# A two-layer graph network on one core: layer 0 takes three of 64 row tiles per octet from SBUF instead of from HBM

## The chip, the core and the metric

The kernel runs on one core of a Trainium2 chip. The core has five engines that run side by side and wait for each other by semaphores: TensorE (PE, with its weight loads as PEld), VectorE (DVE), ScalarE (ACT), GpSimd (POOL) and SyncE (SP), and 16 DMA engines that they issue transfers to. Times are microseconds on the device. Three timed runs before the change took 3937.28 to 3951.39 us, with a median of 3945.28 us.

## What is computed

Two rounds of message passing over 12500 nodes of 128 features and 200000 edges, sorted by their target node `dst`:

```python
h = relu(layernorm(x))                       # layer 0
msg = h[src] * (edge_attr_6 @ W_rbf.T)
agg = segment_sum(msg, dst)
x = x + silu(agg @ W1.T + b1) @ W2.T + b2
h = relu(layernorm(x))                       # layer 1
msg = silu(concat(h[src], h[dst], edge_attr_16) @ W1 + b1) @ W2 + b2
agg = segment_sum(msg, dst)
out = x + h + silu(concat(h, agg) @ W3 + b3) @ W4 + b4
```

## The kernel before, in words

**Tiles.** A tile is 128 edges, one to a partition; a chunk is eight tiles (1024 edges), a group is four chunks, an octet is two groups. The edges make 196 chunks: octets 0 to 23 and a last group of four (`LAST`), whose last chunk has 320 edges. The nodes are 25 blocks of 4 x 125. Since the edges are sorted by target, the targets of a chunk lie in a window of 112 nodes.

**A chunk in layer 0.** GpSimd gathers eight tiles of rows h[src] from `h_table` in HBM, one indirect DMA per tile (L572), into slot r of a ring of four (`gath`). TensorE multiplies the rbf features by W_rbf (`products`, L1222, with 6 rows of features) into PSUM. VectorE multiplies the gathered rows by that (`mix`, L1010), builds the one-hot matrix of the next chunk (`build_onehot`, L988 and L994), and TensorE sums the messages per window node (`sum_messages`, L1246). ScalarE copies the sums out (`copy_sums`, L666), TensorE applies W1 (`project`, L1261), VectorE adds that into `acc` at the window's place (`add_window`, L1036).

TensorE's order in a step for chunk c: project c-1, sum c, products c+1. VectorE's: mix c, one-hot c+1, window c-1. The products of c+1 need the PSUM that mix c has read, and sum c needs mix c, so sum, products and mix form a loop. GpSimd may be up to four chunks ahead: the node numbers of chunk c+4 are loaded by SP (L446, with the rbf features at L449) once chunk c is summed, and the gather waits for those numbers.

**Chunks 0 to 7** (octet 0) of layer 0 are gathered from x itself while h is still being made, and normalised on their own. Their features, gathers and numbers share the buffer `early_rows`. SP issues their loads, those of the weights, and then a store of zeros to `b_table` (L434), for which VectorE waits ahead of its first step. For octets 1 to 23 each engine runs a loop with eight steps in its body.

**Block work.** Node blocks whose sums are complete go through the rest of layer 0 inside the loop, one per octet: silu on ScalarE after step 2 (L674), W2 on TensorE after step 3 (L1269, L1272), residual and norm on VectorE after step 4 (`take_x2`, L1045 to L871), the turned h for layer 1 after step 5 (L1281; ScalarE copies it to `ht_block` and to `h2_t`, L690 and L691), products with parts of W1 and W3 after steps 6 and 7 (L1292, L1299). Last come the stores of the tables `a_table` and `b_table`.

**Layer 1** gathers projected rows from `a_table`. In its octets 1 to 23 only 61 of 64 tiles are gathered. For the others (`COLUMN_TILES`: one of chunk 4, two of chunk 7) SP loads 128 node numbers (`load_numbers`), ScalarE and VectorE read them into registers and copy 128 columns of `h2_t`, which holds h turned (features on partitions), one instruction of 128 x 1 elements each, into `columns` (`fill_columns`, L795 and L1025), and TensorE multiplies that tile by part of W1 straight into PSUM (L1229). ScalarE fills two of the three tiles, VectorE one. In this layer ScalarE also applies a silu to every chunk (L781) and TensorE turns the one-hot (L1199) and sums degrees (L1251). For this the layer needs no h by rows. In layer 0, h lies in SBUF by rows (`node_rows_buf`) until the blocks' `h2_t` is written over it.

## Time and profile before

| | |
|---|---|
| three timed runs | 3937.28 to 3951.39 us, median 3945.28 |
| the profiled execution | 3939.04 us, span 3937.2 us |
| busy: TensorE, VectorE, ScalarE, GpSimd | 75%, 42%, 34%, 73% of the span |
| gathers of layer 0 after its start | 152.9 to 1984.5 us |
| gathers of layer 1 | 2023.4 to 3906.6 us |
| mean granted clock of TensorE | 0.734 of 2.4 GHz |

### The profile page before, as it was taken

The numbers are of one execution on the slowest core, as the hardware profiler recorded it, in microseconds if no ns is written. First come the engines' busy times: TensorE is split into PE (matmuls) and PEld (weight loads), VectorE is DVE, ScalarE is ACT, GpSimd is POOL, SyncE is SP. The second block draws the span as 40 slices with busy tenths as digits, with TensorE's granted clock in tenths as the row PEclk, the third lists the DMA queues.
The fourth block names the chain that finished last, engine by engine and source line by source line (L and its number), as shares of the span: only waits on it lengthen the run. The fifth ranks groups of instructions, "written<-read, shape, count | busy, mean of one in ns | idle before, by whom it ended". The sixth has DMA issues, their size and how long they took to land.

```text
span 3937.2 us, 76078 instructions
## 1 busy us (share of the span) xinstructions
PE 2961.9 (75%) x18017; PEld 2667.2 (68%) x18017; DVE 1634.9 (42%) x5620; ACT 1344.4 (34%) x7315; POOL 2888.8 (73%) x3074
## 2 busy tenths in 40 slices
PE   3878777778777887788767777777777777777777
PEld 2777776767776776677656666666666666666666
DVE  6433333333333333333334445544544554445444
ACT  6211010011101010101114555655655665556554
POOL 7577777777777777777747777777777777777775
PEclk9675656565656556655668788888888888888888
DMA  7122222222222222222222222223222322222222
GB/s 201 41 75 69 66 66 69 74 66 66 69 71 69 66 66 74 69 66 66 76 62 67 72 76 75 72 74 77 73 72 73 78 72 72 74 73 71 71 73 61
DMA packets 281040, 287.97 MB, mean 73 GB/s; under 512 B 127875, under 2 KB 226183, under 8 KB 279417
## 3 DMA queue, kind: packets, MB, share of 16 engines
q0 software_dynamic: 97888, 200.47, 20.1%
q1 hardware_dynamic: 168079, 65.63, 6.7%
q10 hardware_dynamic: 14765, 19.20, 1.8%
q14 instruction: 292, 2.39, 0.2%
q8 instruction: 16, 0.26, 0.0%
HBM read 252.98 MB, written 32.06 MB: 72 GB/s over the span
## 4 chain that ended last, share of the span: by engine, by line
POOL 36%; PE 23%; issue 23%; ACT 7%; DVE 6%; DVEq 2%; SPq 1%; ACTq 1%; DMA 1%; POOLq 0%
POOL gath L572 36%; PE psum L1246 12%; PE psum L1226 5%; ACT columns_act L795 4%; DVE onehot L994 3%; PE psum L1251 3%; ACT gath L781 2%; PE psum L1199 2%; SPq L424 1%; ACTq L791 1%; DVE columns_dve L1025 1%; DVEq L1021 1%; DVE rel L988 1%; PE psum L1222 1%; DVE gath L1010 1%
## 5 line engine op out<-in xcount | busy, mean ns | idle before, releaser
L572 POOL DMA_INDIRECT gath<-a_table,idst x1495 | 1410.3, 943 | 511.8 <-issue 446.1
L572 POOL DMA_INDIRECT gath<-h_table,idst x1500 | 1415.6, 944 | 486.4 <-issue 458.9
L1246 PE MATMUL psum<-onehot,gath 128*128 128x112 f32 x6192 | 1227.7, 380 | 518.1 <-DVE gath L1010 430.4
L1246 PEld LDWEIGHTS psum<-onehot,gath 128*128 128x128 f32 x6192 | 1151.4, 286 | 562.5 <-DVE gath L1010 410.9
L1010 DVE TENSOR_TENSOR gath<-gath,psum 128x1024 f32<-128x1024 f32 (+2 forms) x388 | 463.5, 1195 | 1940.5 <-DMA gath<-h_table,idst 1068.4
L795 ACT COPY columns_act<-node_rows_buf 128x1 f32 x5888 | 588.7, 187 | 230.3 <-issue 227.6
L666 ACT COPY sums<-psum 128x112 f32<-128x112 f32 x392 | 96.0, 245 | 1626.9 <-PE psum L1246 1616.4
L1222 PE MATMUL psum<-w_rbf_s,lhs 6*128 6x128 f32 x3064 | 564.2, 354 | 0.0
L1222 PEld LDWEIGHTS psum<-w_rbf_s,lhs 6*128 6x128 f32 x3064 | 517.3, 258 | 33.4 <-issue 27.5
L1199 PE MATMUL psum<-ident_h,onehot 128*112 128x128 bf16 x1564 | 137.4, 237 | 405.3 <-DVE onehot L994 404.7
L1226 PE MATMUL psum<-win_b,lhs 128*128 128x128 f32 x3128 | 434.1, 293 | 1.1 <-ACT lhs L776 1.1
L994 DVE TENSOR_TENSOR onehot<-rel,psum 128x896 f32<-128x896 f32 x392 | 425.5, 1085 | 14.7
L1025 DVE COPY columns_dve<-node_rows_buf 128x1 f32 x2944 | 345.4, 154 | 198.2 <-issue 198.2
L1226 PEld LDWEIGHTS psum<-win_b,lhs 128*128 128x128 f32 x3128 | 394.7, 204 | 29.0 <-issue 15.7
L1199 PEld LDWEIGHTS psum<-ident_h,onehot 128*112 128x112 bf16 x1564 | 113.5, 144 | 435.6 <-issue 435.5
L781 ACT ACTIVATE gath<-gath 128x1024 f32<-128x1024 f32 x196 | 205.9, 1050 | 215.2 <-DVE gath L1010 132.1
L776 ACT CAST lhs<-psum 112x1024 f32<-112x1024 bf16 x196 | 196.2, 1001 | 119.3 <-PE psum L1199 118.0
L665 ACT COPY deg<-psum 1x112 f32<-1x112 f32 x196 | 47.3, 241 | 278.9 <-PE psum L1251 273.7
L1251 PE MATMUL psum<-onehot,ones_h 128*1 128x112 bf16 x1564 | 141.2, 248 | 0.0
L1036 DVE TENSOR_TENSOR acc<-acc,psum 128x112 f32 x392 | 105.2, 268 | 67.9 <-PE psum L1261 53.3
L1251 PEld LDWEIGHTS psum<-onehot,ones_h 128*1 128x1 bf16 x1564 | 99.7, 97 | 30.5 <-issue 20.9
L1261 PE MATMUL psum<-sums,w_s 128*128 128x112 f32 x392 | 113.7, 383 | 6.8 <-issue 6.4
(139 smaller groups left out, 1660.7 us busy)
## 6 DMA issues: line engine op xcount, KB each, us to landing
gath<-h_table,idst POOLq DMA_INDIRECT x1500
gath<-a_table,idst POOLq DMA_INDIRECT x1495
lhs<-in_ef SPq DMA_DIRECT2D x195, 64.0 KB
win_b<-b_table SPq DMA_DIRECT2D x196, 56.0 KB
idst<-in_ids SPq DMA_DIRECT2D x382, 8.0 KB
node_rows_buf<-in_x ACTq DMA_DIRECT2D x5, 1120.0 KB
h_table<-node_rows_buf ACTq DMA_DIRECT2D x5, 1120.0 KB
x_block<-in_x SPq DMA_DIRECT2D x25, 224.0 KB
```

The lines of the kernel that those rows point to most:

```text
L572: pool.indirect_dma_start(out=gath[0:rows, r, t, :], out_offset=None, in_=table, in_offset=bass.IndirectOffsetOnAxis(ap=idst[0:rows, r, t: ...
L776: nc.scalar.copy(lhs[0:WINDOW, r, 0:k * rows], ps_oht[0:WINDOW, 0:k * rows]).then_inc(turned_copied, 1)
L781: nc.scalar.activation(gath[0:rows, r, 0:k, :], gath[0:rows, r, 0:k, :], ACT.Silu).then_inc(messages_ready, 1)
L795: last = nc.scalar.copy(columns[name][:, a + e:a + e + 1], h2_t[:, bass.ds(node, 1)])
L994: nc.vector.tensor_tensor(onehot[0:rows, r % 2, 0:k, :], rel[0:rows, r % 2, 0:k].unsqueeze(2).broadcast_to([rows, k, WINDOW]), iota[0:rows ...
L1010: last = nc.vector.tensor_tensor(gv, gv, ps_pre[0:rows, 0:n, :], ALU.add if layer else ALU.mult)
L1025: last = nc.vector.tensor_copy(columns[name][:, a + e:a + e + 1], h2_t[:, bass.ds(node, 1)])
L1199: last = nc.tensor.transpose(ps_oht[0:WINDOW, t * rows:(t + 1) * rows], oh[:, t, 1:2 * WINDOW:2], ident_h[0:rows, 0:rows])
L1222: last = nc.tensor.matmul(ps_pre[0:rows, t, :], feats[0:N_RBF, t * rows:(t + 1) * rows], w_rbf_s[:, :], start=True, stop=True)
L1226: last = nc.tensor.matmul(ps_pre[0:rows, t, :], lhs[:, r, t * rows:(t + 1) * rows], win_b[:, r, :], start=True, stop=n < 0)
L1246: last = nc.tensor.matmul(ps_sum, messages[:, t, :], onehot[0:rows, r % 2, t, :], start=(t == 0), stop=(t == k - 1))
L1251: last = nc.tensor.matmul(ps_deg, ones_h[0:rows, :], oh[:, t, 1:2 * WINDOW:2], start=(t == 0), stop=(t == k - 1))
```

## The change

1. In octets 1 and 2 of layer 0 (now written out, not in the loop), TensorE turns the 100 tiles of h in `node_rows_buf` (`turn_nodes`, four tiles to a group, after steps 0 to 4, behind the products of the next chunk), and ScalarE copies each group from PSUM (banks 6 and 7 by turns) to `h_t` (`place_nodes`), 12500 columns in the place of `early_rows`. At step 5 TensorE waits until all groups handed to ScalarE so far are placed.
2. In octets 3 to 23 of layer 0 three tiles are not gathered: one of chunk 4, two of chunk 6. SP loads their numbers with the loads of steps 0 and 1, ScalarE (two tiles) and VectorE (one) copy columns out of `h_t` by the tables `ACT_FILLS[0]` and `DVE_FILLS[0]`. Since layer 0 needs the rows, TensorE turns each tile back after the chunk's products (`ps_col`, bank 6), VectorE copies it into the chunk's slot of `gath`, and multiplies it by its rbf product in an instruction of its own.
3. The rbf features of a chunk are laid in two halves: tiles 0 to 3 on partitions 0 to 5 and tiles 4 to 7 on partitions 32 to 37, by two DMAs in place of one; W_rbf lies at both places, and the matmuls of a tile read from its half.
4. To make room, `lhs` lies in the place of `h_t` (only layer 1 uses it now), `ht_buf` in `u_block`, `b_stage` in `h_block` (with waits: ScalarE's `normalise2` for `b_stored`, VectorE's `keep_ab` for `xh_ready`), and small buffers of the start lie in `early_rows`.

The tables and loops of layer 1 are those of before.

```diff
-COLUMN_TILES = {4: ("act0",), 7: ("act1", "dve0")}
+COLUMN_TILES = ({4: ("act0",), 6: ("act1", "dve0")}, {4: ("act0",), 7: ("act1", "dve0")})
+ACT_FILLS = ({0: (("act0", 0, 48),), 1: (("act0", 48, 96),), 2: (("act0", 96, 128), ("act1", 0, 16)),
+              3: (("act1", 16, 64),), 4: (("act1", 64, 128),)},
...
+DVE_FILLS = ({0: ("dve0", 0, 32), 1: ("dve0", 32, 64), 2: ("dve0", 64, 96), 3: ("dve0", 96, 112),
+              4: ("dve0", 112, 128)},
...
+PLAIN_OCTETS = ((1, 2), ())
+FIRST_FILLED = (3, 1)
+TURN_STEPS = 5
...
+            for g in range(FEATURE_ROWS):
+                sp.dma_start(w_rbf_s[feature_rows(g), :], w_rbf_t).then_inc(early_weights_loaded, 16)
...
+                load_feats(feats_of(c), rbf[c * N_RBF:(c + 1) * N_RBF, :], K, P, early_feats_loaded[c])
...
+            def place_nodes(q, g):
+
+                act.wait_ge(nodes_turned, q * TURNS + g + 1)
+                act.sem_inc(waited["act"], 1)
+                nc.scalar.copy(h_t_by_tile[:, BT * g:BT * (g + 1), :],
+                               psum[:, 6 + g % 2, 0:BN].rearrange("f (t p) -> f t p", p=ROWS)).then_inc(nodes_placed, 1)
...
                 gv = gath_of(RING * i + r) if early_h else gath[0:rows, r, 0:n, :]
+                if n < k and layer == 0:
+                    nc.vector.tensor_copy(gath[:, r, n:k, :], ps_col[:, 0:k - n, :]).then_inc(placed_columns, 1)
                 last = nc.vector.tensor_tensor(gv, gv, ps_pre[0:rows, 0:n, :], ALU.add if layer else ALU.mult)
...
+                elif n < k:
+                    chunks = sorted(COLUMN_TILES[0])
+                    dve.wait_ge(placed_columns, len(chunks) * octet_count(0, q, i[0])
+                                - (len(chunks) - 1 - chunks.index(i[1] * RING + r)))
+                    dve.sem_inc(waited["dve"], 1)
+                    col = gath[:, r, n:k, :]
+                    last = nc.vector.tensor_tensor(col, col, ps_pre[:, n:k, :], ALU.mult)
...
+                        row, a = feature_rows(t // (K // FEATURE_ROWS)), t % (K // FEATURE_ROWS)
+                        tile = feats_of(g) if early_h else feats[:, r, :]
+                        last = nc.tensor.matmul(ps_pre[0:rows, t, :], tile[row, a * rows:(a + 1) * rows],
+                                                w_rbf_s[row, :], start=True, stop=True)
...
+                if layer == 0:
+                    for n, name in enumerate(by_column):
+                        last = nc.tensor.transpose(ps_col[:, n, :], columns[name][:, :], ident[:, :])
...
+            def turn_nodes(q, g):
+
+                pe.wait_ge(h_ready, PIECES)
+
+                pe.wait_ge(nodes_placed, done(q * TURNS + max(g - 1, 0)))
+                for t in range(BT):
+                    last = nc.tensor.transpose(psum[:, 6 + g % 2, t * ROWS:(t + 1) * ROWS], node_rows(BT * g + t, 1),
+                                               ident[0:ROWS, 0:ROWS])
+                last.then_inc(nodes_turned, 1)
```

## Rows read from the trace of the kernel before

**Rows 1.** The page: the chain by engine, and the group of layer 0's gathers (section 5).

```profile
POOL 36%; PE 23%; issue 23%; ACT 7%; DVE 6%; DVEq 2%; SPq 1%; ACTq 1%; DMA 1%; POOLq 0%
...
L572 POOL DMA_INDIRECT gath<-h_table,idst x1500 | 1415.6, 944 | 486.4 <-issue 458.9
```

**Rows 2.** The view of L572 from 152 to 1990 us: ns min/median/max, first and last start.

```profile
L572 POOL DMA_INDIRECT gath<-h_table,idst x1468: 898/944/1412, 152.9 to 1984.5; - x184
...
  DMA idst<-in_ids: 27.3, 1
```

**Rows 3.** The view of L1010 from 300 to 1900 us: what ended its waits.

```profile
  DMA gath<-h_table,idst: 984.7, 158
  PE psum L1222: 12.2, 2
```

**Rows 4.** Busy time by stretch: PE, PEld, DVE, ACT, POOL, then PEclk, DMA share, GB/s.

```profile
300.00:1900.00 1600.00, 1260.39 (x6100) 1138.35 (x6099) 551.74 (x1180) 172.58 (x361) 1209.31 (x1283) 0.61 0.27 69
```

**Rows 5.** The view of L572 in layer 1, to 3300 us and after.

```profile
L572 POOL DMA_INDIRECT gath<-a_table,idst x978: 940/944/957, 2079.6 to 3299.1; - x196
...
L572 POOL DMA_INDIRECT gath<-a_table,idst x467: 938/944/954, 3299.1 to 3899.2; - x156
```

**Rows 6.** The page, section 5: column copies and silu of layer 1.

```profile
L795 ACT COPY columns_act<-node_rows_buf 128x1 f32 x5888 | 588.7, 187 | 230.3 <-issue 227.6
...
L1025 DVE COPY columns_dve<-node_rows_buf 128x1 f32 x2944 | 345.4, 154 | 198.2 <-issue 198.2
...
L781 ACT ACTIVATE gath<-gath 128x1024 f32<-128x1024 f32 x196 | 205.9, 1050 | 215.2 <-DVE gath L1010 132.1
```

**Rows 7.** Timelines: VectorE and ScalarE near 183 us, VectorE near 3312.

```profile
183.40 0.69 DVE L1045 TENSOR_TENSOR x_block<-x_block,psum 125x512 f32<-125x512 f32 x1
...
188.51 1.22 DVE L1010 TENSOR_TENSOR gath<-gath,psum 128x1024 f32<-128x1024 f32 x1
...
191.13 0.26 DVE L1036 TENSOR_TENSOR acc<-acc,psum 128x112 f32 x1
...
198.78 0.58 ACT L691 COPY node_rows_buf<-psum 128x500 f32 x1
...
3312.27 0.28 DVE L1012 COPY gath<-psum 128x128 f32<-128x128 f32 x1
```

**Rows 8.** TensorE's timeline behind the gathers, chunks 9 to 20.

```profile
147.24 3.32 PE L1246 MATMUL psum<-onehot,gath 128*128 128x112 f32 x16
...
153.84 3.75 PE L1246 MATMUL psum<-onehot,gath 128*128 128x112 f32 x16 [0.91 <-DVE gath L1010]
...
171.39 3.76 PE L1246 MATMUL psum<-onehot,gath 128*128 128x112 f32 x16 [0.61 <-DVE gath L1010]
...
182.75 2.65 PE L1246 MATMUL psum<-onehot,gath 128*128 128x112 f32 x16
...
189.79 3.76 PE L1246 MATMUL psum<-onehot,gath 128*128 128x112 f32 x16 [1.97 <-DVE gath L1010]
...
197.18 1.09 PE L1281 MATMUL psum<-ident,h_block 125*128 125x125 f32 x4
...
213.72 2.66 PE L1246 MATMUL psum<-onehot,gath 128*128 128x112 f32 x16 [1.01 <-DVE gath L1010]
...
236.02 3.75 PE L1246 MATMUL psum<-onehot,gath 128*128 128x112 f32 x16 [1.49 <-DVE gath L1010]
...
247.38 2.77 PE L1246 MATMUL psum<-onehot,gath 128*128 128x112 f32 x16
```

**Rows 9.** TensorE by stretch: busy, granted clock, DMA share, GB/s.

```profile
160.00:170.00 10.00, 9.39 (x41) 0.50 0.24 57
```

**Rows 10.** Timelines of the start: SP, VectorE, GpSimd.

```profile
12.39 9.41 SPq L424 DMA_DIRECT2D m_s<-in_m  x1
...
65.16 0.35 DVE L963 TENSOR_REDUCE span_max<-psum 1x1 f32<-1x196 f32 x1 [3.28 <-DMA b_table<-onehot]
...
152.95 0.94 POOL L572 DMA_INDIRECT gath<-h_table,idst  x1 [27.25 <-DMA idst<-in_ids]
```

More of the change, by code:

```diff
@@ L528, in edge_sweeps @@
                                     load_next(p - 1)
+                    for s in range(OCTET):
+                        if layer or s >= RING:
+                            load_step(1, s)
+                    if layer == 0:
+                        load_octet(2)
+                    with sp.Fori(2 if layer else 3, OCTETS) as p:
+                        load_octet(p)
                     for r in range(RING):
@@ L605, in edge_sweeps @@
                         gather_group(layer, table, q, 1)
-                    with pool.Fori(1, OCTETS) as p:
+                    for p in PLAIN_OCTETS[layer]:
+                        gather_group(layer, table, q, (p, 0))
+                        gather_group(layer, table, q, (p, 1))
+                    with pool.Fori(FIRST_FILLED[layer], OCTETS) as p:
                         gather_group(layer, table, q, (p, 0))
@@ L751, in _ @@
                                     block_part0(8, p - 1)
+                        if not isinstance(p, int):
+                            for fill in ACT_FILLS[0].get(s, ()):
+                                fill_columns(0, q, p, *fill)
+                for p in PLAIN_OCTETS[0]:
+                    octet(p)
+                with act.Fori(FIRST_FILLED[0], OCTETS) as p:
+                    octet(p)
                 with act.If(early > 0):
@@ L782, in silu_messages, with step @@
                                      ).then_inc(messages_ready, 1)
[L784 to L799 removed]
+            def step(q, i, r, fills=()):
                 g = q * N_CHUNKS + RING * number(i) + r
@@ L815, in _ @@
                     for s in range(OCTET):
[L816 removed]
+                        step(q, group(s, p), s % RING, ACT_FILLS[1].get(s, ()))
                         if s == 2:
@@ L1125, in edge_sweeps @@
                                     block_part(s, p - 1)
+                    for p in PLAIN_OCTETS[layer]:
+                        octet(p)
+                    with dve.Fori(FIRST_FILLED[layer], OCTETS) as p:
+                        octet(p)
                     for r in range(RING):
@@ L1352, in edge_sweeps @@
                                         block_part(part, p - 1)
+                    for p in PLAIN_OCTETS[layer]:
+                        octet(p)
+                    with pe.Fori(FIRST_FILLED[layer], OCTETS) as p:
+                        octet(p)
                     for r in range(RING):
```

223 lines of the change are left out of this document (124 added, 99 removed), and 2 rows, old and new, of the table ACT_FILLS.

## The prediction

> **What bounds the kernel now.** I read the page first. Of the chain that ended last, 36% of the span is GpSimd's gathers at L572 and 23% is "issue", which on GpSimd is the pause between two gathers; TensorE has 23% [rows 1]. The groups show where that is: 1500 gathers of h rows in layer 0, 0.944 us each, with about 0.3 us of issue before each [rows 1], and as many less a few of projected rows in layer 1.
>
> Next the view of L572 in layer 0. From 152.9 us to 1984.5 us GpSimd issues 1468 gathers and waits for data once, for 27.3 us, ahead of the first of them [rows 2]. So one gather costs (1984.5 - 152.9) / 1467 = 1.248 us, a chunk of eight 9.99 us, and an octet of eight chunks (64 gathers) 79.9 us. On the other side VectorE's mix (L1010) is let go 158 times of 160 by the gather's landing and twice by TensorE, after 984.7 / 158 = 6.2 us of idle time each [rows 3]. Layer 0 after its start is bound by the number of gathers and nothing else. TensorE is 79% busy there, but at a mean granted clock of 0.61 of 2.4 GHz, that is, most of the time at 1.2 [rows 4].
>
> Layer 1 already fetches three tiles per octet as columns. Its octets have 61 gathers and would take 76.1 us; up to 3300 us they nearly do (978 gathers in 1219.5 us, 1.248 each), after that 467 gathers take 599.2 us, 1.286 each: 78.4 us per octet [rows 5]. There the ring of four slots is full and the loop through TensorE, VectorE and ScalarE sets the pace. The change doesn't touch that loop, so I carry layer 1 over unchanged.
>
> **The removed gathers.** Three tiles in each of octets 3 to 23: 21 x 3 = 63 gathers x 1.248 us = 78.6 us off GpSimd. This is the whole gain, and it is had only if nothing else takes more than 61 x 1.248 = 76.1 us per octet.
>
> **Filling the columns.** The prices stand in layer 1, for the same instructions: ScalarE (588.7 + 230.3) / 5888 = 0.139 us per column, VectorE (345.4 + 198.2) / 2944 = 0.185 us [rows 6]. Per octet that is 256 columns, 35.6 us, on ScalarE, which is 11% busy in layer 0 [rows 4], and 128 columns, 23.6 us, on VectorE, which is 34% busy. Neither becomes a bound by its sum. What counts is where they lie. In steps 0 to 2 VectorE does mix, one-hot and window in 2.9 us (188.51 to 191.39) [rows 7], then 32 columns, 5.9 us: 8.8 us of a gather's 9.99. It fits with 1.2 us to spare. In step 4 it does 2.9 + 16 columns 3.0 + the block's norm 5.1 (183.40 to 188.51) [rows 7] = 11.0 us: 1 to 2 us late, made up in step 5, which has no fill. ScalarE has 64 columns (8.9 us) in step 4 and 48 with a silu and two table loads (10 us) in step 2. The columns of chunk 6 are then ready about 9.2 us after chunk 4 is summed; TensorE asks for them after the sum of chunk 5, 8 to 9 us after the same point. I take 0 to 1 us of wait, inside the ring's slack.
>
> **The filled chunks.** TensorE adds three transposes per octet, 1.09 / 4 = 0.27 us each at the lower clock [rows 8]: 0.8 us. VectorE's mix becomes a copy out of PSUM (0.28), a product over 7 or 6 of the 8 tiles (so many eighths of 1.22), and a last one over the rest, for which I take the copy's 0.28 as the nearest row [rows 7]: about 0.4 us more, twice an octet, 0.8 us. The matmuls of rbf have the same columns and the same count at another partition; I take their time as unchanged (bounds: from no gain to half of what lies between sum and next sum, some 4 us a chunk, neither of which an octet bound by GpSimd would show).
>
> The Trainium skill (TensorE: Matmul & The Clock Gate, Part 3) says that matmuls in different row groups run beside each other. Here tiles 0 to 3 stand in one group and 4 to 7 in the other, so a neighbour differs once in a chunk. By that rule I would expect hardly anything, and no row of the kernel before shows such a pair.
>
> **Can the loop keep 76.1 us?** In layer 0 the loop is sum, products, mix. At 1.2 GHz its period is 8.77 us (two turns from 153.84 to 171.39), and the clock stays there although TensorE pauses only 0.61 us a turn [rows 8, 9]. Eight of these are 70.2 us, without the block work. But there is one octet in the trace that runs with full slots, behind the gathers: from the sum of chunk 12 at 182.75 to that of chunk 20 at 247.38, 64.6 us with a block's work in it [rows 8]; the clock rises in the dense block parts. To this I add what the change puts in: steps 0 to 2 took 22.3 us (213.72 to 236.02) and are held to VectorE's 3 x 8.8, so 4.1; step 4 goes from 7.0 (182.75 to 189.79) to 11.0, so 4.0; transposes 0.8, mixes 0.8. That is 74.3 us, 1.8 us under GpSimd's 76.1. GpSimd remains the bound, with little in hand. For hiccups I charge 4 us in all (bounds 0, and the rival's 48 below).
>
> **The start.** SP sends nine small DMAs more (rbf of eight chunks in two halves, w_rbf twice) ahead of the store of zeros to b_table, and VectorE waits 3.28 us for that store at 65.16 [rows 10]. SP's queue stalls at that time, 9.41 us in its longest single issue [rows 10]. A delay passes into the chain of the first eight chunks, and by it to the gather at 152.95. I take 2 us, between 0 (the stall ends when the loads of x are through, whatever stands in the queue) and one more such stall, 9.
>
> **Turning h.** In octets 1 and 2, 100 transposes (0.27 us, or half of it at the upper clock) and 25 copies of 500 columns, 0.58 us on ScalarE as in L691 [rows 7], which alternate banks and stay behind TensorE. Two or three groups a step: 2.2 to 3.3 us on TensorE after the products, of which 0.6 us fall into the pause for the mix. After the full stop at 152.95 [rows 10] the slots come free just in time: numbers for chunk 13 go out when chunk 9 is summed, 157.6, and are wanted at 162.9; for chunk 14 at 166.4 and 172.9 [rows 8]. For chunk 12 they went out at the end of its sum, 150.6, and the gather began 2.4 us later, so 2.9 and 4.1 us are free. Turning delays the sums by 1.6 and 4.3, then 5.9 and 8.6, where some 5 are free: GpSimd loses about 4 us. Bounds: 0 if the denser TensorE keeps its upper clock, and 27 (all 100 transposes at 0.27, no cover). The gather itself is still 64 per octet here. Everything else of the move of buffers (ht in u_block, b in h_block, lhs over h_t) orders steps that are already in that order; one DMA landing (b_stored of the block before) is waited for an octet after its issue. At the two last blocks, which follow closely, it may cost 0 to 3 us; I take 1.
>
> **The sum.** The profiled execution took 3939.04 us (span 3937.2). 3939.0 - 78.6 + 4 + 2 + 4 + 1 = 3871. The three timed runs before have their median at 3945.3, 6 us above that execution; half of that on top: **3874 us**. Own range 3858 to 3892.
>
> A rule that speaks against all this: VectorE and GpSimd share SBUF interfaces, says the Trainium skill (GPSIMD Engine Reference, Key points), and a VectorE copy in a two-port mode contends with GpSimd. The trace disagrees in price: in layer 1 the gathers lie among 2944 such column copies and have the same median of 944 ns and spacing of 1.248 us as in layer 0 [rows 2, 5]. It enters below as a rival for what it is worth.
>
> **Rivals.**
> (1) *The loop sets the pace at layer 1's rate.* If the fills tie VectorE and ScalarE as they do there, an octet takes 78.4 us. For it: the same fills, and late layer 1 is bound just so. Against it: layer 1 has a silu of 1.05 us in every chunk's loop [rows 6], the turning of the one-hot and the degree sums, and layer 0 none of these. Saved are 21 x (79.9 - 78.4) = 31 us: 3939 - 31 + 3 + 7 (start and turning) = 3918. The difference to the sum, 21 x 2.3 = 48 us, is the other end of "hiccups".
> (2) *TensorE stays at 1.2 GHz although it is behind; slower.* Place: octets 3 to 23 of layer 0. Price per octet: 70.2 + 9 of block work (10.8 us at that clock, 1.8 of it in pauses) + 0.8 + 0.8 + 3 for step 4 = 83.8 us. It decides from 79.9 up. For it: three turns at 150 to 178 us with hardly a pause and a clock of 0.50 [rows 9], and 0.61 over the layer. Against: the octet of 64.6 us, and the block parts raise the clock. 21 x 3.9 = 82 us: 3939 + 82 + 3 + 7 = 4031.
> (3) *Turning h stops the ring:* 25 us for GpSimd instead of 4: 3895.
> (4) *Column copies hold GpSimd* by the shared interface: the 128 copies of 0.154 us would add 19.7 us per octet, 21 x 19.7 - 79 = +335, some 4280. Nothing in rows 5 bears it out.
>
> **Chances.** Forecast 0.68, (1) 0.20, (3) 0.06, (2) 0.05, (4) 0.01. The range goes from 3856, the forecast without turning and start costs, to 3918, which takes in (3) and half of (1). A change within 0.3% (12 us) can't be told from none. Faster: the forecast, (3) and most of (1), 0.91; same 0.03, the slow end of (1); slower 0.06.
>
> **What would show it.** In the profile after, L572 on h_table has 1437 gathers of 944 ns at 1.248 us; one long wait for numbers near 150 us and some of 1 to 2 us in octet 1; mixes in octets 3 to 23 still let go by the gather. The last h gather starts near 1912 us and layer 1 lasts as before. I am wrong if GpSimd waits for numbers again and again after 400 us (1, 2; the clock tells which), if the mixes are let go by TensorE or the columns, or if a gather takes longer than 0.944 us (4).

## The result, and the profile after

The changed kernel takes 3843.97 us (median of 4 runs, 3835.86 to 3845.82), the kernel before beside it 3943.82 us (median of 4, 3937.28 to 3951.39). The ratio is 0.9742, 95% interval 0.9719 to 0.9765: 100 us faster. 3874 had been forecast, in a range of 3856 to 3918. The sign, the mechanism and layer 0 were right; the time lies 12 us under the range. The profiled execution took 3845.8 us (span 3844.0), 93.2 us less than that of before.

First the page of the kernel after: the chain by engine, and the two groups of gathers.

```profile
POOL 33%; PE 24%; issue 23%; ACT 10%; DVE 6%; ACTq 2%; DVEq 1%; DMA 1%; POOLq 0%; SPq 0%
...
L621 POOL DMA_INDIRECT gath<-a_table,idst x1495 | 1410.6, 944 | 496.9 <-issue 448.3
L621 POOL DMA_INDIRECT gath<-h_table,idst x1437 | 1359.8, 946 | 465.6 <-issue 436.8
```

There are 1437 gathers of h rows where there were 1500 [rows 1], at 946 ns each against 944. To see where the 93 us came from, I cut both spans at four gathers: the first of chunk 12 (the 33rd of layer 0), the last of layer 0, and the first and last of layer 1. All are start times of rows on GpSimd's gather line, worked out alike for every kernel that was run:

```
                        chunk 12   last of  first of   last of  layer 1's  gap between  tail behind
                                   layer 0  layer 1    layer 1  stretch    layers       the last
before                     152.9    1984.5    2023.4    3906.6     1883.2      38.9        30.6
after                      151.5    1908.1    1950.6    3815.6     1865.0      42.5        28.4
```

So 93.2 = 76.4 (up to the last gather of layer 0) - 3.6 (the gap) + 18.2 (layer 1, whose code had not changed) + 2.2 (the tail). The forecast had 67.6, all of it in layer 0 and nothing in layer 1.

**Layer 0.** The view of L621 after, from 151 to 1913 us (ns min/median/max, first and last start), and what its waits ended with (us, times):

```profile
L621 POOL DMA_INDIRECT gath<-h_table,idst x1405: 892/944/1429, 151.5 to 1908.1; - x176
...
  issue: 427.0, 1401
  DMA idst<-in_ids: 28.8, 4
```

Rows 2 answer to this. There is one long wait for numbers (27.90 us, a fence below) and three that make 0.9 us together; otherwise GpSimd doesn't wait for the loop. The spacing is (1908.1 - 151.5) / 1404 = 1.251 us, where it was 1.248.

The view of the mix (L1083) after, from 300 to 1850 us: what ended VectorE's idle time before it.

```profile
L1083 DVE TENSOR_TENSOR gath<-gath,psum x163: 943/1221/1223, 303.6 to 1848.1; 128x1024 f32<-128x1024 f32 x122, 128x896 f32<-128x896 f32 x21, 128x768 f32<-128x768 f32 x20
...
  PE psum L1310: 114.2, 31
  DMA gath<-h_table,idst: 66.1, 33
  issue: 7.4, 20
```

In the 41 filled chunks of this stretch VectorE waits ahead of another instruction, the copy that puts the turned-back tiles into `gath` (L1082), just before the mix:

```profile
L1082 DVE COPY gath<-psum x41: 291/293/426, 321.2 to 1847.9; 128x128 f32<-128x128 f32 x21, 128x256 f32<-128x256 f32 x20
...
  PE psum L1321: 120.9, 22
  DMA gath<-h_table,idst: 50.6, 19
```

In the kernel before the mix sat idle 6.2 us ahead of nearly every chunk, and the gather let it go [rows 3]. Now VectorE fills columns in that time. With both lines together it waits for a gather 52 times (117 us) and for TensorE 53 times (235 us: the products at L1310, and the turned-back tiles at L1321). The loop runs just behind GpSimd, without holding it. TensorE's clock stays where it was (0.62 against 0.61 [rows 4]):

```profile
300.00:1900.00 1600.00, 1225.59 (x6428) 1091.23 (x6427) 907.34 (x3983) 712.71 (x5700) 1210.45 (x1279) 0.62 0.29 71
```

**The start and the gap.** Timelines of after (start, length, what, and in brackets the idle time before and what ended it): SP's longest issue, VectorE at the wait for the store of zeros, GpSimd at chunk 12, and GpSimd at the first gather of layer 1. Rows 10 answer to the first three.

```profile
12.02 6.79 SPq L467 DMA_DIRECT2D m1b_s<-in_m  x1
...
62.92 0.35 DVE L1034 TENSOR_REDUCE span_max<-psum 1x1 f32<-1x196 f32 x1 [3.30 <-DMA b_table<-onehot]
...
151.47 0.94 POOL L621 DMA_INDIRECT gath<-h_table,idst  x1 [27.90 <-DMA idst<-in_ids]
...
1950.62 0.95 POOL L621 DMA_INDIRECT gath<-a_table,idst  x1 [41.63 <-DMA idst<-in_ids]
```

**Layer 1.** Busy time from 2100 to 3800 us, and what GpSimd waited for in that stretch; first the kernel before, then the one after:

```profile
2100.00:3800.00 1700.00, 1265.55 (x9448) 1139.49 (x9445) 817.69 (x3581) 975.97 (x6338) 1274.17 (x1351) 0.85 0.29 73
...
  DMA idst<-in_ids: 21.9, 31
```

```profile
2100.00:3800.00 1700.00, 1257.10 (x9585) 1128.16 (x9582) 825.37 (x3595) 982.22 (x6381) 1284.94 (x1363) 0.86 0.29 74
...
  DMA idst<-in_ids: 7.0, 23
```

Twelve more gathers in the same 1700 us (1363 against 1351), and 7.0 us of waits for numbers in place of 21.9. A wait for numbers means that the ring was full and the loop was behind. In the kernel before the loop fell behind in the second half of the layer [rows 5]; in the one after, it hardly held GpSimd: 1495 gathers in 1865.0 us are 1.248 us each, GpSimd's own rate.

### The profile page after: what moved, and what is told of

Read it like the earlier page. It is cut to its first block, busy times and chain, and to the rows that moved or that the text cites. A ratio compares the mean times of both kernels' runs of the same rounds, so it can differ in the third digit from the quotient of the medians.

```text
span 3844.0 us, 94060 instructions
## 1 busy us (share of the span) xinstructions
PE 2842.7 (74%) x18180; PEld 2538.4 (66%) x18180; DVE 1965.8 (51%) x8392; ACT 1900.2 (49%) x12716; POOL 2833.5 (74%) x3011
## 4 chain that ended last, share of the span: by engine, by line
POOL 33%; PE 24%; issue 23%; ACT 10%; DVE 6%; ACTq 2%; DVEq 1%; DMA 1%; POOLq 0%; SPq 0%
POOL gath L621 33%; PE psum L1337 13%; ACT columns_act L768 6%; PE psum L1314 5%; PE psum L1342 3%; DVE onehot L1065 3%; ACT gath L867 2%; PE psum L1286 2%; ACTq L764 1%; ACT node_rows_buf L696 1%; PE psum L1310 1%; DVE columns_dve L1106 1%; DVE rel L1059 1%; DVE gath L1083 1%; DMA node_rows_buf<-in_x 0%
## 5 line engine op out<-in xcount | busy, mean ns | idle before, releaser
L621 POOL DMA_INDIRECT gath<-a_table,idst x1495 | 1410.6, 944 | 496.9 <-issue 448.3
L621 POOL DMA_INDIRECT gath<-h_table,idst x1437 | 1359.8, 946 | 465.6 <-issue 436.8
L1337 PE MATMUL psum<-onehot,gath 128*128 128x112 f32 x6192 | 1178.3, 369 | 528.7 <-DVE gath L1083 414.1
L1337 PEld LDWEIGHTS psum<-onehot,gath 128*128 128x128 f32 x6192 | 1104.2, 276 | 573.5 <-DVE gath L1083 389.8
L1083 DVE TENSOR_TENSOR gath<-gath,psum 128x1024 f32<-128x1024 f32 (+2 forms) x388 | 454.7, 1172 | 1050.1 <-PE psum L1314 513.0
L768 ACT COPY columns_act<-early_rows 128x1 f32 x5376 | 537.5, 187 | 334.0 <-issue 333.8
L1310 PE MATMUL psum<-w_rbf_s,feats 6*128 6x128 f32 x3064 | 460.3, 359 | 9.2 <-ACT columns_act L768 6.6
L1065 DVE TENSOR_TENSOR onehot<-rel,psum 128x896 f32<-128x896 f32 x392 | 425.3, 1085 | 35.9 <-issue 18.2
L1310 PEld LDWEIGHTS psum<-w_rbf_s,feats 6*128 6x128 f32 x3064 | 414.1, 254 | 41.8 <-issue 34.5
L1314 PE MATMUL psum<-win_b,early_rows 128*128 128x128 f32 x3128 | 426.7, 290 | 1.1 <-ACT early_rows L862 1.1
L1106 DVE COPY columns_dve<-early_rows 128x1 f32 x2688 | 315.3, 154 | 198.3 <-issue 198.3
L1314 PEld LDWEIGHTS psum<-win_b,early_rows 128*128 128x128 f32 x3128 | 387.4, 201 | 29.1 <-issue 15.9
L867 ACT ACTIVATE gath<-gath 128x1024 f32<-128x1024 f32 x196 | 205.9, 1050 | 213.7 <-DVE gath L1083 133.6
L862 ACT CAST early_rows<-psum 112x1024 f32<-112x1024 bf16 x196 | 195.9, 1000 | 113.3 <-PE psum L1286 112.1
```

Of the source, the lines that this page charges most:

```text
L621: pool.indirect_dma_start(out=gath[0:rows, r, t, :], out_offset=None, in_=table, in_offset=bass.IndirectOffsetOnAxis(ap=idst[0:rows, r, t: ...
L768: last = nc.scalar.copy(columns[name][:, a + e:a + e + 1], by_node[:, bass.ds(node, 1)])
L862: nc.scalar.copy(lhs[0:WINDOW, r, 0:k * rows], ps_oht[0:WINDOW, 0:k * rows]).then_inc(turned_copied, 1)
L867: nc.scalar.activation(gath[0:rows, r, 0:k, :], gath[0:rows, r, 0:k, :], ACT.Silu).then_inc(messages_ready, 1)
L1065: nc.vector.tensor_tensor(onehot[0:rows, r % 2, 0:k, :], rel[0:rows, r % 2, 0:k].unsqueeze(2).broadcast_to([rows, k, WINDOW]), iota[0:rows ...
L1083: last = nc.vector.tensor_tensor(gv, gv, ps_pre[0:rows, 0:n, :], ALU.add if layer else ALU.mult)
```

## The experiments

Each ratio is to the kernel before, run on the same chip in the same rounds; what a run shows by the split above stands in a table at the end of this section.

**e1 and e2: both kernels once more**, unedited.

> The kernel before, unchanged, for a second profile. Theory P (layer 1 of the profile before was slow by the chance of that one execution; TensorE's clock changes on a grid that stands anywhere to the program's start): gathers of layer 1 from first to last start take some other time than 1883 us, down to 1865. Theory S (layer 1 is lastingly faster in the changed kernel): again 1880 to 1886 us, with waits for node numbers at the end.

> The changed kernel, unchanged, for a second profile. Theory P: layer 1's gathers may take as long as in the kernel before, anything from 1865 to 1885 us. Theory S: 1862 to 1868 us again. Layer 0's last gather starts near 1908 us in both.

Measured: 3931.77 us, ratio 0.9991 (0.9969 to 1.0013), and 3837.69 us, 0.9741 (0.9704 to 0.9777). Layer 1's stretch was 1879.9 and 1864.9 us, as theory S had it. The difference in layer 1 comes again in another execution of each, so it belongs to the kernels and not to the day.

**e3: the moves without the columns.** The changed kernel, all 64 tiles of an octet gathered in layer 0; h is still turned, the buffers moved, rbf in halves.

```diff
-COLUMN_TILES = ({4: ("act0",), 6: ("act1", "dve0")}, {4: ("act0",), 7: ("act1", "dve0")})
+COLUMN_TILES = ({}, {4: ("act0",), 7: ("act1", "dve0")})
```

(and the tables of fills and loads of layer 0 likewise empty)

> The changed kernel with all 64 tiles of every octet of layer 0 gathered: no numbers, no fills, no tiles turned back. The moves of the buffers, the two halves of rbf and the turning of h in octets 1 and 2 stay. Theory S with the moved buffers as its cause: layer 0 as in the kernel before (last h gather near 1984 us, plus what the turning costs, 0 to 4), layer 1 in 1865 us, 3920 us in all. With layer 0's own course as the cause of the fast layer 1: 1883 us there and some 3942 in all.

Measured: 3910.92 us, 0.9935 (0.9916 to 0.9955). The last gather of layer 0 starts at 1980.6 us (before: 1984.5 and 1981.9), so turning h, the moves and the halves cost GpSimd nothing. But 0.65% (26 us) has gone all the same, 18 us of it between the two profiles, and 11 to 14 us in layer 1 (1869.2), in which nothing but the buffers' places differs from the kernel before. Neither theory had this: one expected 1865 us there, the other 1883.

**e4: the gathers left out.** The changed kernel without the 63 gathers and with nothing in their place: no loads of numbers, fills, turned-back tiles or copies. These tiles' rows are then those of an earlier chunk.

```diff
-                for name in by_column:
+                for name in by_column if layer else ():
```

(and the like for `mix`, the fills and the turning)

> The changed kernel with the 63 gathers of layer 0 left out and nothing in their place: no turning of h, no numbers, no columns, no tiles turned back; the mix of a chunk takes all eight tiles in one instruction, three per octet holding old rows. This is the gain of the 63 gathers alone. If GpSimd alone binds layer 0, its last h gather starts at 151.5 + 1404 x 1.248 = 1904 us, 4 us ahead of the changed kernel, and the total is 3838 to 3842 us. If fills and turnings cost more than the trace of the changed kernel lets see, it is 3830 us or less.

Measured: 3854.48 us, 0.9784 (0.9743 to 0.9825). Its last gather of layer 0 starts at 1908.1 us, where it starts with all the column work (1908.1 and, in e2, 1906.1). That it is the same tenth is chance: counted from chunk 12, e4 takes 1755.8 us and the changed kernel 1756.6. In e4, what ended the idle time before the gathers (151 to 1913 us) and before the mixes (300 to 1850 us):

```profile
  DMA idst<-in_ids: 28.8, 2
...
  DMA gath<-h_table,idst: 876.6, 149
  PE psum L1308: 77.0, 14
```

The mix waits for the gather again, 5.9 us a time, and GpSimd is less than 1 us faster for it: the column work is hidden. And leaving work out made the whole *slower* than the changed kernel, which neither expected time had (all four runs of e4 lie above all four of e2, 3845.86 us and more against 3838.99 and less), since layer 1 takes 1878.1 us here. After this the cause had to be sought in something that differs between kernels with the same code in layer 1.

**The pause.** Timelines of ScalarE inside layer 1, at its column copies (16 to a lot, 1.58 us from the first's start to the last's end). First the kernel before, ahead of the copies of the degree sums and message sums (L665, L666):

```profile
2851.42 1.01 ACT L776 CAST lhs<-psum 112x1024 f32<-112x1024 bf16 x1 [0.38 <-PE psum L1199]
2852.56 0.75 ACT L795 COPY columns_act<-node_rows_buf 128x1 f32 x7
2853.48 0.93 ACT L795 COPY columns_act<-node_rows_buf 128x1 f32 x9 [0.18 <-issue]
2854.80 0.24 ACT L665 COPY deg<-psum 1x112 f32<-1x112 f32 x1 [0.38 <-issue]
2854.95 0.24 ACT L666 COPY sums<-psum 128x112 f32<-128x112 f32 x1
```

then the kernel after, ahead of a silu (L867):

```profile
2771.32 1.58 ACT L768 COPY columns_act<-node_rows_buf 128x1 f32 x16 [0.75 <-issue]
2773.84 0.28 ACT L768 COPY columns_act<-node_rows_buf 128x1 f32 x2 [0.94 <-issue]
2774.30 1.39 ACT L768 COPY columns_act<-node_rows_buf 128x1 f32 x14 [0.18 <-issue]
2775.60 1.05 ACT L867 ACTIVATE gath<-gath 128x1024 f32<-128x1024 f32 x1
```

A lot breaks in two, with 0.18 us of idle time "issue" in the middle of copies that wait for nothing. I counted the instructions of the engine's stream as the trace has them, from the silu of the octet's first step (595 per octet on ScalarE, 396 on VectorE), and asked after which of them such a break stands. It is at the same position in each of 20 octets:

```
ScalarE  before, e1      34, 162, 418          VectorE  before, e5       229
         after, e2       116, 244, 372, 500             after            73, 201, 329
         e3              263, 391                       e3, e4           90, 218, 346
         e4              82, 210, 338, 466
```

(116 and 244 show it in part of the octets only.) Positions in one kernel lie 128 or 256 apart; at 290 and 546 of the kernel before, for one, other instructions stand, where a break can't be seen. So each of these engines pauses once in 128 instructions, about 0.28 us on ScalarE and 0.35 on VectorE by the lengthening of a lot. What differs between two kernels with the same loop is where in the loop the pauses fall. They stay at their positions from octet to octet although 595 is no multiple of 128, so they seem to go by the place of the instructions in the program and not by how many have run.

**e5 to e8: the kernel before with nothing but its place changed.** Semaphore increments that nobody waits for stand in an engine's stream between the layers: 46 on ScalarE (e5), 28 on VectorE (e6), both (e7), 64 on TensorE (e8).

```diff
+            for _ in range(46):
+                act.sem_inc(waited["act"], 1)
+
             def copy_turned(q, i, r):
```

> The kernel before, with 46 semaphore increments more on ScalarE between the layers, which nobody waits for. They cost 2 us at most there and shift ScalarE's code of layer 1 by 46 instructions, so that the pauses that come once in 128 instructions fall where they do in the changed kernel. Theory F (layer 1's pace hangs on where these pauses fall in the octet): if ScalarE's are the ones, the stretch of layer 1's gathers is 1865 to 1872 us in place of 1880 to 1883, the total 10 to 18 us lower. Theory H (what layer 0 leaves behind, or the buffers' places, make the difference): 1880 to 1883 us, and the total as before.

> The same with 28 increments on VectorE in place of ScalarE's: its code of layer 1 stands to the blocks of 128 as in the changed kernel. Theory F, if VectorE's pauses are the ones: 1865 to 1872 us. Theory H: 1880 to 1883 us.

> Both shifts together. Theory F with ScalarE or VectorE: 1865 to 1870 us in layer 1, total 10 to 20 us under the kernel before. If neither this nor the two single shifts do it and the PE shift does, it is TensorE's code. Theory H: 1880 to 1883 us.

> The kernel before with 64 increments on TensorE between the layers, half a block of 128; where the changed kernel's code stands is not known for this engine. Theory F for TensorE: layer 1's stretch changes by more than 5 us one way or the other. Otherwise 1880 to 1883 us.

Measured: e5 3907.39 us, 0.9927 (0.9904 to 0.995); e6 3935.74, 0.9987 (0.9971 to 1.0002); e7 3914.12, 0.9938 (0.9918 to 0.9959); e8 3940.3, 1.0002 (0.9983 to 1.0021). The 46 increments on ScalarE make layer 1 take 1865.1 us in the *old* kernel (1865.3 in e7), as theory F had it. The time fell by more than the 10 to 18 us expected, 34 us in e5 and 28 in e7, since the tail fell too (18.2 and 25.1 us against 30.6). The same stretch of e5 as in the fences above, and what GpSimd waited for:

```profile
2100.00:3800.00 1700.00, 1254.42 (x9630) 1127.49 (x9627) 826.65 (x3594) 988.25 (x6387) 1284.96 (x1363) 0.87 0.29 74
...
  DMA idst<-in_ids: 1.2, 4
```

1363 gathers, as in the kernel after. VectorE's place alone leaves the stretch at 1885.5 us. With TensorE's (e8) it is 1892.7 us, 9 to 13 more than before and e1 and beyond the 5 us that the expectation allowed; the profiled execution was the slower end of e8's ten (3951.12 us), and their median is that of the kernel before. So TensorE's place gains nothing here, and whether it costs the stretch something is open.

**e9 to e11: the kernel after with its places put back.** 82 increments on ScalarE (82 = 128 - 46; e9), 100 on VectorE (e10), both (e11), by the same edit.

> The changed kernel with 82 semaphore increments in ScalarE's stream between the two layers (they do no work; 82 = 128 - 46, so that every instruction of ScalarE's layer-1 loop stands, counted modulo 128, where it stood in the kernel before). Theory (layer 1's gain of 18 us is the place of ScalarE's pause in its loop): the layer-1 gathers' stretch goes from 1865 back to 1880 to 1883 us, the TensorE clock in it from 0.857 to about 0.85, and the time to about 3860 us (0.978 to 0.980 of the kernel before, against 0.974 for the changed kernel). Rival (something that layer 0's form leaves behind makes layer 1 faster, such as an idle queue or the clock): the stretch stays at 1865 and the time at 3842.

> The changed kernel with 100 semaphore increments in VectorE's stream between the layers, which puts VectorE's pauses in the layer-1 loop back to their place of the kernel before (position 229 of the loop's body in place of 73, 201 and 329). Theory: nothing in the gathers' stretch (1865 us), since only ScalarE's pause is on the path; the tail behind the last gather may fall from 26 to 28 us towards the 18 us that the combination of this place with ScalarE's new one showed, which would make 3834 us against 3842. Rival (the 18 us tail was a matter of chance and not of places): the tail is 25 to 28 us and the time 3842 plus or minus 4.

> Both sets of increments together (82 on ScalarE, 100 on VectorE): layer 1's loop in the very places of the kernel before, layer 0 of the changed kernel. Theory: layer 1's stretch 1880 to 1883 us as before, time about 3860 us; the difference from the kernel before is then layer 0's 76 us and the start's alone. Rival as for ScalarE's increments alone: 3842.

Measured: e9 3855.01 us, 0.979 (0.9766 to 0.9815); e10 3829.79, 0.9725 (0.9702 to 0.9748); e11 3858.8, 0.98 (0.9782 to 0.9818). With ScalarE's pause back at 162 and 418 layer 1 takes 1883.7 us (e9) and 1876.0 (e11, a little under the 1880 expected); what GpSimd waited for in e9:

```profile
  DMA idst<-in_ids: 27.8, 34
```

The rival (something that the new layer 0 leaves behind speeds layer 1) falls. In e10 the stretch stays 1865.1 and the tail shrinks to 18.7 us, as expected. That the time fell with it is not clear of noise: e10's interval overlaps that of the changed kernel (0.9719 to 0.9765). What the tail is made of, the rows at the end show. The mixes of the last two chunks of layer 1, after and then e10:

```profile
3823.37 1.22 DVE L1083 TENSOR_TENSOR gath<-gath,psum 128x1024 f32<-128x1024 f32 x1 [5.86 <-PE psum L1314]
...
3829.39 0.68 DVE L1083 TENSOR_TENSOR gath<-gath,psum 80x512 f32<-80x512 f32 x1 [3.46 <-PE psum L1314]
```

```profile
3810.75 1.22 DVE L1083 TENSOR_TENSOR gath<-gath,psum 128x1024 f32<-128x1024 f32 x1 [6.30 <-DMA gath<-a_table,idst]
...
3816.82 0.68 DVE L1083 TENSOR_TENSOR gath<-gath,psum 80x512 f32<-80x512 f32 x1 [3.44 <-PE psum L1316]
```

After, the last mix starts 13.8 us behind the last gather (3815.6) and is held by TensorE: the loop was more than a chunk behind, inside the ring, which the gathers' stretch doesn't show but the end does. In e10 the mix of the chunk before is let go by its gather, and the last mix stands 4.8 us behind the last gather (3812.0).

**e12: the rbf passes in turn.** The changed kernel with the tiles of a chunk in the order 0, 4, 1, 5, 2, 6, 3, 7, so that neighbours always lie at different partition offsets.

```diff
-                for t in range(k):
+                half = K // FEATURE_ROWS
+                for t in ([t for a in range(half) for t in range(a, k, half)] if layer == 0 else range(k)):
```

> The changed kernel with layer 0's rbf passes of a chunk issued in the order 0, 4, 1, 5, 2, 6, 3, 7, so that neighbours always lie at different partition offsets; same passes, same results. If two passes at different offsets run beside one another (which the changed kernel shows at three places of each chunk: a start 0.004 us behind its neighbour), all 8 tiles' passes go in pairs and a chunk's 16 passes fall from 3.09 us to about 1.7 us at the lower clock and from 1.73 to about 1.0 at the higher; rival (the overlap at the three places is the switch of the weights' place alone): 3.1 and 1.7 as they are. The time in either case: 3842 plus or minus 5, since GpSimd's gathers set layer 0's pace; 30 us more if so much less of TensorE's work brings its clock down in layer 0 so far that the loop passes the gathers.

Measured: 3827.0 us (3825.31 to 3827.98), 0.9714 (0.9699 to 0.9728). A chunk's 16 passes at either clock in three kernels: before (one offset), after (two, one switch), and e12:

```profile
310.58 2.05 PE L1222 MATMUL psum<-w_rbf_s,lhs 6*128 6x128 f32 x16
319.52 3.78 PE L1222 MATMUL psum<-w_rbf_s,lhs 6*128 6x128 f32 x16
```

```profile
317.55 3.09 PE L1310 MATMUL psum<-w_rbf_s,feats 6*128 6x128 f32 x16
327.57 1.71 PE L1310 MATMUL psum<-w_rbf_s,feats 6*128 6x128 f32 x16
```

```profile
342.25 2.08 PE L1311 MATMUL psum<-w_rbf_s,feats 6*128 6x128 f32 x16
351.06 1.16 PE L1311 MATMUL psum<-w_rbf_s,feats 6*128 6x128 f32 x16
```

3.78, 3.09 and 2.08 us at the lower clock; 2.05, 1.71 and 1.16 at the upper. Passes at different offsets do run beside one another: in e12 every second pass starts 0.002 to 0.008 us behind its neighbour. The gain is less than expected (1.7 and 1.0 us). TensorE's clock over the span is 0.739 against 0.741. The time had been expected at 3842 plus or minus 5 and is 3827.0. The profiles differ by 18.8 us: start 3.8, layer 0's gathers 2.0, gap 10.2, tail 2.8 and layer 1 nothing. But the intervals of the two ratios overlap (0.9719 to 0.9765 for the changed kernel), so it isn't shown that the order of the passes gained time.

**e13: e12 and e10 together. e14: a third place.** e13 is both edits; e14 is the changed kernel with 46 increments on ScalarE, so that the pause falls at 198, 326 and 454.

> The two edits that each made the changed kernel faster, together: layer 0's rbf passes in the order 0, 4, 1, 5, 2, 6, 3, 7, and 100 semaphore increments in VectorE's stream between the layers. If the first gains in layer 0 and at the gap between the layers (span 3825.2: start 3.8 us, gathers of layer 0 2.0 us, gap 10.2 us, tail 2.8 us) and the second in the tail alone (28.4 to 18.7 us), they add: the gap 32 to 35 us, the tail about 19 us, the time about 3817 us. Rival (each is one draw of a spread of places, and the gap and the tail don't keep what they showed): the gap 37 to 43 us or the tail 25 to 31 us, and 3827 us or more.

> The changed kernel with 46 semaphore increments in ScalarE's stream between the layers: a third place of ScalarE's pause in layer 1's loop (the body's positions 70, 198, 326, 454, 582 in place of 116, 244, 372, 500, or of the kernel before's 34, 162, 290, 418, 546). If the kernel before's place is an unlucky one (a pause at 418 ends just ahead of the cast and the copies that the loop waits for), this one gives the gathers' own 1865 us, like the changed kernel's, and 3842 us in all. Rival (the changed kernel's place is the lucky one, and most places cost): 1875 to 1885 us, and 3855 to 3860 us.

Measured: e13 3822.89 us (3818.06 to 3827.33), 0.9701 (0.9676 to 0.9726); e14 3861.18, 0.9791 (0.9764 to 0.9819). In e13 the two did not add: the gap was 38.3 us, where e12 had 32.3, and the tail 21.0, where e10 had 18.7. Its time can't be told from e12's. The gap of 32.3 does not come again with the same edit, so it looks like scatter. The tail does better: with ScalarE's new place it is 18.2, 18.7 and 21.0 us in the three kernels that have VectorE's pause at 229 (e5, e10, e13), and 25.1 to 28.4 in the four that have it at 73, 201 and 329. e14's layer 1 takes 1885.6 us, with 32.1 us of waits for numbers in 46 places:

```profile
  DMA idst<-in_ids: 32.1, 46
```

So the expectation that the old place was the unlucky one is wrong, and its rival right: the changed kernel's place is the lucky one. Of five places of ScalarE's pause one gives 1865, one 1869, and three 1876 to 1893; three of the five (e3, e4, e14) were seen in one profile each.

The split of all runs, and the loop's mean period per chunk in layer 1 (mix to mix, chunks 8 to 191), for which GpSimd's gathers would allow 1.248 x 61 / 8 = 9.52. The last column has one or more of ScalarE's positions as a name for the place (372 stands for 116, 244, 372 and 500):

```
                      last of   gap    stretch  tail   loop    break of ScalarE at
                      layer 0          layer 1         period
before                 1984.5   38.9   1883.2   30.6   9.717   162, 418
e1  before again       1981.9   36.2   1879.9   29.8   9.686   162, 418
e6  VectorE moved      1980.8   36.3   1885.5   31.6   9.720   162, 418
e8  TensorE moved      1987.1   38.6   1892.7   30.9   9.760   162, 418
e5  ScalarE moved      1985.7   36.2   1865.1   18.2   9.539   372
e7  both moved         1983.7   38.5   1865.3   25.1   9.571   372
e3  moves only         1980.6   35.9   1869.2   33.2   9.643   263, 391
after                  1908.1   42.5   1865.0   28.4   9.593   372
e2  after again        1906.1   40.0   1864.9   25.8   9.579   372
e10 VectorE back       1908.0   38.9   1865.1   18.7   9.543   372
e12 rbf in turn        1902.3   32.3   1865.0   25.6   9.572   372
e13 e10 and e12        1901.3   38.3   1864.9   21.0   9.552   372
e9  ScalarE back       1903.6   36.9   1883.7   30.6   9.709   162, 418
e11 both back          1905.8   43.3   1876.0   30.8   9.665   162, 418
e14 third place        1903.3   41.8   1885.6   31.5   9.722   198, 326, 454
e4  gathers left out   1908.1   38.9   1878.1   31.0   9.680   82, 210, 338, 466
```

Every kernel with the break at 372 has 1865, whatever else is in it, and none of the others has. The period is above 9.52 in all of them. What differs is whether the ring of four chunks (38 us) takes it: over 183 chunks the loop of the kernel after falls (9.593 - 9.52) x 183 = 13 us behind, that of the kernel before 36 us, by this estimate.

## Why the prediction was right, and where it failed

**The 63 gathers (-78.6): right.** Over the six profiles of the old layer 0 (before, e1, e5 to e8) the last h gather starts at 1984.0 us on average, over the nine of the new one (with e4) at 1905.2. That is 78.8 us, but the nearness to 78.6 is in part luck: 2.6 us of it are the start. From chunk 12 to the last gather the six take 1831.1 to 1831.7 us and the nine 1754.3 to 1756.6, on average 1831.4 and 1755.2, so the gathers gave 76.2.

**The loop stays under 76.1 us per octet: right**, as e4 shows best. The margin was thin where I took it to be thin: chunks are let go by TensorE as often as by the gather. I had forecast that they would still be let go by the gather, which is wrong. It was harmless, since the ring took it. The columns cost a little more than layer 1's rows said:

```profile
L768 ACT COPY columns_act<-early_rows 128x1 f32 x5376 | 537.5, 187 | 334.0 <-issue 333.8
...
L1106 DVE COPY columns_dve<-early_rows 128x1 f32 x2688 | 315.3, 154 | 198.3 <-issue 198.3
```

(537.5 + 334.0) / 5376 = 0.162 us on ScalarE in place of 0.139, and 0.191 in place of 0.185 on VectorE. The difference is idle time in front of copies, not a longer copy.

**Hiccups (+4) and turning h (+4): too high together.** GpSimd waited 0.9 us in three places, not 1 to 2 us several times over, and e3's last h gather stands no later than that of before. Between chunk 12 and the last gather the time fell by 1831.6 - 1756.6 = 75.0 us, 3.6 short of 78.6; but e4, without any fill, takes as long (1755.8), so most of these 3.6 us are no hiccups. Nor did every gather get slower: eleven of the 1405 last 1.16 to 1.43 us in place of 0.944, 4.0 us more together (one with 0.5 us in the kernel before, 15 with 3.3 us in e4), and the spacing of the others is 1.248 us as before. Why these last longer no run shows.

**Start (+2): wrong sign, small.** The wait for the store of zeros ended at 62.92 us, not later than the old 65.16 but earlier, and SP's longest issue took 6.79 in place of 9.41 [rows 10]. Chunk 12's gather started at 146.0 to 152.8 us in the kernels with the new start, and at 149.6 to 155.5 with the old one.

**The last two blocks (+1), 0 to 3 allowed:** the gap between the layers grew from 38.9 to 42.5 us in the pair of profiles. It lies between 32 and 43 over the kernels with the new layer 0, e4 among them, and between 36 and 39 without, so that the runs don't tell a cost of 3.6 us from scatter. This stays open.

**"The change doesn't touch that loop, so I carry layer 1 over unchanged": the step that failed.** Layer 1 was carried over at 1883.2 us and took 1865.0. I had the reading right that the loop sets the pace in the second half of layer 1 [rows 5], and nearly the right size of it: 78.4 us per octet against GpSimd's 76.1. What I missed is that a loop only 2 to 3% behind its rival is at the mercy of tenths of a microsecond. A place in the program worth 0.28 us of pause per 128 instructions decides how far over 9.52 us per chunk it comes to lie, 9.54 to 9.59 us or 9.64 to 9.76, and with it whether the ring of four absorbs it. That took 18.2 us off the stretch and 2.2 off the tail: 20.4 us of the 25.6 by which the forecast's sum was short. The rest is 4.4 (8 us for turning and hiccups, 3.6 had), 3.4 (start) and -2.6 (gap). With these 20.4 us back the time would have been some 3864 us, inside the range. They are luck and no merit of the change: e9 and e11, with ScalarE's old place, are 83 and 79 us faster than the kernel before (3855.01 and 3858.8 us), and that is what the change itself is worth. The missing rival would have been *layer 1 draws another place*: its stretch down to GpSimd's 1.248 x 1494 = 1864.5 us at best, that is -19, and by e8 to some +9 at worst. The trace of before held what was needed for the first: the gathers' own rate [rows 5]. The tail comes on top, 30.6 us before and 18.2 in e5, so that the place was worth up to some 31 us.

**The half of 6 us** between profile and median (+3) didn't help either: the medians differ by 99.9 us and the profiles by 93.2.

**Slips of the working.** The range's lower end of 3856 is called the forecast without turning and start costs, but that is 3874 - 4 - 2 = 3868, and with every charge at nothing 3939.0 - 78.6 + 3 = 3863: the 3856 rested on no term. The last h gather "near 1912" has the start and the turning in it but not the hiccups; with them it is 1916 (measured 1908.1). And the 467 gathers of late layer 1 run from 3299.1 to 3899.2, that is 600.1 / 466 = 1.288 us and 78.6 us per octet, not 1.286 and 78.4. None of this changes the outcome.

**The rivals.** (1) fell: no octet of 78.4 us in layer 0. (2) fell, although the clock was 0.62: at that clock the loop still fits. (3) fell by e3. (4) fell: gathers of 946 ns amid 8064 column copies, against 944, and 946 too in e4, where layer 0 has no column copy. The Trainium skill's rule of shared SBUF interfaces (GPSIMD Engine Reference, Key points) has no size in these copies that the trace could show.

**rbf "as unchanged": wrong in size, without effect on the time.** The 16 passes went from 3.78 to 3.09 us at the lower clock, 0.69 us per chunk or 5.5 us per octet of slack for the loop, which my 74.3 us per octet did not have in it. The Trainium skill's rule (TensorE: Matmul & The Clock Gate, Part 3: matmuls in different row groups run at once, with starts some 4 ns apart) agrees with the trace: some passes start 0.004 to 0.006 us behind their neighbour, three in a chunk after. I applied it too narrowly, by counting one switch as worth "hardly anything". e12 shows the whole of it: 1.8 times as fast as one offset.

## What to carry to other kernels

Code that a change doesn't touch can change its time: where a loop's period is within some per cent of the engine that should bound it, price the draw of places as a term of its own, from the pace of the bounding engine on the one side to the worst stretch in the trace on the other, and before crediting an edit with tenths of a per cent, run the old kernel with a few idle instructions put into each engine's stream. A stretch of a queue that runs at its own rate doesn't say that the loop behind it keeps up; the length of the tail does. And small-K matmuls whose operands can lie at different partition offsets should be issued in turn between the offsets, not one half after the other: it costs a line (and the load in two halves) and took 45% off them here, though it isn't shown to have gained time, since they were not the bound.

## What the runs showed of the hardware

A pause once in 128 instructions, per engine, seen on ScalarE (a lot of 16 copies with a pause takes 0.28 us longer) and VectorE (0.35 us), at fixed positions of the loop's body, which move when instructions are put in ahead of the loop. No wait and no DMA of the kernel stands at it. The queue of instruction transfers (transfers, MB, share) carried more in the longer program, before and then after:

```profile
q14 instruction: 292, 2.39, 0.2%
```

```profile
q14 instruction: 542, 4.44, 0.4%
```

From 2100 to 3800 us, in layer 1, it is the other way round, before and then after:

```profile
q14 instruction: 260, 2.13, 0.4%
```

```profile
q14 instruction: 243, 1.99, 0.4%
```

That is 8.2 KB to a transfer, and one transfer less per octet. The packet records of the traces set them beside the pauses. Over 22 octets a transfer starts 0.45 to 0.95 us behind the instruction at 34, 162, 290, 418 and 546 of ScalarE's body in 17 or 18 of them each in the kernel before, and behind that at 116, 244, 372 and 500 in 22, 18, 17 and 14 of them after; behind a position taken at random it is one or two. That instruction already stands behind the pause, and the transfer starts about 0.67 us later. So the pauses go with instruction transfers, but they are not the wait for the data of that transfer. From 300 to 1850 us, in layer 0, the kernel before has no such transfer at all, and the kernel after has 264.

Not shown is why ScalarE stops for this, nor why a pause at 418 or 198 costs layer 1 about 18 us and one at 372 nothing. The pause at 418 breaks the lot behind which the copies of the degree and message sums stand (2854.80 in the fence above, 0.38 us after the lot's last copy), while the one at 372 stands ahead of a silu. The number of pauses differs too: 595 instructions hold five with the old place, e3's and e14's (259 to 265 transfers in those 1700 us) and four with the changed kernel's and e4's (241 to 243). But the number doesn't decide it, since e4 has four and takes 1878.1 us, and e3 five and 1869.2. The loop is 0.12 us per chunk longer with the old place (9.717 against 9.593), 1.0 us per octet, where one pause more is 0.28. TensorE's granted clock in the stretch may be another part, but it doesn't follow the period everywhere: 0.85 before (9.717) and 0.86 to 0.87 with the place at 372, and 0.86 in e4 as well (9.680).

The last surprise is that layer 0 bore 66 us of added work per octet on two engines (256 copies of 0.162 and 128 of 0.191 us, that is 41.5 on ScalarE and 24.4 on VectorE) at a cost to GpSimd's path of less than 1 us (from chunk 12 on 1756.6 us with it, 1755.8 without), with TensorE at 1.2 GHz for most of it.
